# Fills of the scratch regions issued inside SyncE's second-stage loop, and a new order of VectorE's and the first tile's steps

**Profiler page.** How to read it: one execution, slowest core, us unless ns; L and a number is a source line. 1 busy time by engine, 2 the same in 40 slices (tenths; PEclk the granted TensorE clock), 3 DMA queues, 4 the chain that set the end, 5 groups by cost and what they waited for, 6 DMA issues and landing times.

```text
span 609.1 us, 15623 instructions
## 1 busy us (share of the span) xinstructions
PE 505.0 (83%) x3810; PEld 467.5 (77%) x3810; DVE 514.0 (84%) x2176; ACT 332.1 (55%) x812; POOL 331.7 (54%) x375
## 2 busy tenths in 40 slices
PE   1858888888888884108999999999999999999992
PEld 0647666677666673008999999999999999999992
DVE  5599889989998888606988999989889989998982
ACT  4757476777775652004555555555555555555550
POOL 3024142755767777473555555555555565555554
PEclk9988799999997886557999999999999999999997
DMA  7944833444311111596776777787777787777720
GB/s 225 238 122 135 265 105 91 147 121 134 115 42 49 56 51 54 147 256 187 222 224 198 221 212 218 240 235 234 218 214 238 222 235 221 210 213 231 202 81 1
DMA packets 92200, 104.00 MB, mean 171 GB/s; under 512 B 14035, under 2 KB 63469, under 8 KB 92112
## 3 DMA queue, kind: packets, MB, share of 16 engines
q1 hardware_dynamic: 79168, 80.27, 46.4%
q0 software_dynamic: 11216, 21.44, 10.7%
q10 hardware_dynamic: 1728, 1.29, 0.9%
HBM read 79.90 MB, written 26.56 MB: 175 GB/s over the span
## 4 chain that ended last, share of the span: by engine, by line
DVE 64%; issue 14%; PE 9%; DVEq 4%; DMA 2%; POOL 2%; ACT 2%; POOLq 1%; ACTq 0%; SPq 0%
DVE xn L1102 8%; DVE with_low L1110 8%; DVE plus_low L1130 8%; DVE with_both L1115 7%; DVE xt_lo L1094 5%; DVE pre L775 5%; PE ps_h L1175 4%; DVE st L792 3%; DVE st L712 2%; DVE result L1135 2%; DVEq L1115 2%; DVE pay_early L783 2%; ACT xn L583 1%; POOL scratch L551 1%; DVEq L1110 1%
## 5 line engine op out<-in xcount | busy, mean ns | idle before, releaser
L566 POOL DMA_INDIRECT out<-result,out_at x182 | 183.3, 1007 | 142.4 <-DVE result L1135 112.2
L1271 PE MATMUL ps_y<-w_all,gel 128*128 x1456 | 177.0, 275 | 0.0
L1271 PEld LDWEIGHTS ps_y<-w_all,gel 128*128 128x128 f32 x1456 | 170.0, 192 | 0.0
L682 ACT ACTIVATE gel<-ps_hid,w_s 128x256 f32<-128x256 f32 x364 | 143.0, 475 | 32.4 <-PE ps_hid L1262 31.4
L551 POOL DMA_INDIRECT scratch<-pay_early,rows_at x80 | 82.0, 1025 | 105.7 <-issue 54.9
L675 ACT ACTIVATE xt_hi<-ps_xt 128x256 fp32r<-128x256 f32 x91 | 35.0, 385 | 139.7 <-PE ps_xt L1248 136.2
L1260 PE MATMUL ps_hid<-xt_hi,w_s 128*128 128x256 f32 x364 | 110.6, 304 | 0.0
L1261 PE MATMUL ps_hid<-xt_lo,w_s 128*128 128x256 f32 x364 | 102.9, 283 | 0.0
L1262 PE MATMUL ps_hid<-xt_hi,w_s 128*128 128x256 f32 x364 | 102.7, 282 | 0.0
L1115 DVE SCALAR_TENSOR_TENSOR with_both<-b_rows,pay_c,with_low 128x128 f32<-128x128 f32 x182 | 56.0, 349 | 25.9 <-DVE with_low L1110 25.9
L1175 PE MATMUL ps_h<-w_c,xt 128*128 128x256 f32 x256 | 71.8, 431 | 0.0
(11 more groups left out here) (169 smaller groups left out, 716.6 us busy)
## 6 DMA issues: line engine op xcount, KB each, us to landing
w_s<-w_dram SPq DMA_DIRECT2D x182, 257.0 KB
pay_c<-scratch SPq DMA_DIRECT2D x91, 133.0 KB
xs<-in_x SPq DMA_DIRECT2D x32, 256.0 KB, 3.5
adjs<-in_adj SPq DMA_DIRECT2D x32, 256.0 KB, 3.9
out<-result,out_at POOLq DMA_INDIRECT x182
scratch<-zeros POOLq DMA_DIRECT2D x16, 133.0 KB, 4.8
w_dram<-w_block POOLq DMA_DIRECT2D x1, 2056.0 KB, 9.3
scratch<-pay_early,rows_at POOLq DMA_INDIRECT x80
```

The costliest lines, as they stand in the source:

```text
L566: pool.indirect_dma_start(out_rows, bass.IndirectOffsetOnAxis(out_at[:, t % OUT_RING, s:s + 1], 0), result[:, t % OUT_RING, s], None, boun ...
L682: last = nc.scalar.activation(gel[:, t % 2, HC * i + c], ps_hid[:, t % 2, i, c], ACT.Gelu, bias=bias[:, c:c + 1])
L1271: last = nc.tensor.matmul(ps_y[t % 2][:, s, i], gel[:, t % 2, HC * i + c, s * P:s * P + P], w2_all[:, c, bass.ds(e * P, P)], start=c == 0, ...
```

**Old kernel.**

| what | value |
|---|---|
| VectorE (DVE) busy, whole span | 514.0 us (84%) |
| TensorE (PE) busy, whole span | 505.0 us (83%) |
| first stage, 60 to 180 us: DVE busy | 112.23 of 120 us |
| second stage, 300 to 500 us: PE busy | 199.68 of 200 us |
| PE busy between 250 and 275 us | 1.17 of 25 us |
| SyncE's issue of one row load, at 322.57 us | 0.33 us |
| SyncE's issue of two weight loads, at 323.16 us | 0.91 us |
| SyncE's next row load after that | 325.96 us |

**Computes.**

```
x = x + relu(LN(x) @ W_upd + mean over neighbours(LN(x) @ W_msg) + bias)   # 128 graphs, 128 nodes, 128 features
p = softmax(LN(x) @ gate_w + gate_b)                                       # 8 experts
cw = top-2 of p, at their experts, 0 elsewhere                             # not renormalised
x = x + sum over e of cw[:, e] * (gelu(LN(x) @ W1[e] + b1[e]) @ W2[e] + b2[e])
```

**Change tried.** SyncE issues all 28 fills: 4 where it issued 4, and the others inside its second-stage loop, fill t + 4 behind the loads of tile t. ScalarE and GpSimd issue none. Tiles 0, 1 and 2 to 3 become three norm groups in place of two. The projection of tile 0 and the copies of its result come ahead of the turn of tile 1 and its copy, and the weights are centred one round later. VectorE's order inside a round changes: steps that depend on the one before (degrees, norms, routes) get statistics or other wide steps between them, and in rounds that end no route group three route steps come earlier.

```diff
@@ -37,7 +37,7 @@
 W1_ROW = 2 * H + HC
 
 
-NORM_GROUPS = [1, 3] + 7 * [4]
+NORM_GROUPS = [1, 1, 2] + 7 * [4]
 ROUTE_GROUPS = [1, 1, 2] + 5 * [4] + 4 * [2]
 SIZES = sorted(set(ROUTE_GROUPS))
 MOST = 4 * G
@@ -56,8 +56,7 @@
 SHARES = {1: [27], 2: [18, 27], 3: [9, 18, 27], 4: [9, 18, 27, 27]}
 
 
-SP_FILLS = 4
-ACT_FILLS = 12
+FILL_AHEAD = 4
 
 ROWS_AHEAD = 3
 ROWS_RING = 8
@@ -390,10 +389,6 @@
             at = NP * sum(G * m + 1 for m in SIZES if m < n)
             return goes_on[:, at:at + NP * (G * n + 1)]
 
-        def fill(engine, at, p):
-            engine.dma_start(scratch[bass.ds(at, SLOTS)].rearrange("(q s) c -> q (s c)", s=SUB), zeros[:])\
-                  .then_inc(filled[p], 16)
-
         @block.sync
         def _(sp):
             def load_x(k):
@@ -433,12 +428,16 @@
             for k in range(TILES - X_RING + ADJ_RING, TILES):
                 load_adj(k)
 
+            def fill(p):
+
+                if p < NP:
+                    at = sp.value_load(fill_row[0:1, p:p + 1], min_val=0, max_val=NP * REGION - SLOTS)
+                    sp.dma_start(scratch[bass.ds(at, SLOTS)].rearrange("(q s) c -> q (s c)", s=SUB), zeros[:])\
+                      .then_inc(filled[p], 16)
 
             sp.wait_ge(fill_ready, 1)
-            _, at = nc.values_load_multi_w_load_instructions(
-                fill_row[0:1, 0:SP_FILLS], engines=[mybir.EngineType.SP], min_val=0, max_val=NP * REGION - SLOTS)
-            for p in range(SP_FILLS):
-                fill(sp, at[p], p)
+            for p in range(FILL_AHEAD):
+                fill(p)
 
             planned = {}
 
@@ -471,10 +470,13 @@
             sp.wait_ge(scattered, 16 * GRAPHS)
             for t in range(W1_RING):
                 load_rows(t)
+            for t in range(W1_RING):
+                fill(t + FILL_AHEAD)
             for t in range(W1_RING, PTILES):
                 read_plan(t)
                 load_rows(t)
                 load_w1(t)
+                fill(t + FILL_AHEAD)
 
             for i in range(OUT_RING):
                 sp.wait_ge(out_stored[i], 32 * len(range(i, PTILES, OUT_RING)))
@@ -552,14 +554,6 @@
                                                 None, bounds_check=NP * REGION - 1, oob_is_err=False)\
                             .then_inc(scattered, 16)
 
-            pool.wait_ge(fill_ready, 1)
-            for first_p in range(ACT_FILLS, NP, 8):
-                _, at = nc.values_load_multi_w_load_instructions(
-                    fill_row[0:1, first_p:first_p + 8], engines=[mybir.EngineType.Pool],
-                    min_val=0, max_val=NP * REGION - SLOTS)
-                for i in range(8):
-                    fill(pool, at[i], first_p + i)
-
             for t in range(PTILES):
                 pool.wait_ge(result_ready, t + 1)
                 for s in range(SUB):
@@ -631,12 +625,15 @@
 
             for k in range(-STATS_AHEAD, TILES + 1):
                 powers_of = takes_powers(k)
+                if k == -1:
+                    keep_h(0, 0)
+                    keep_h(0, 1)
                 if inside(k + 2) and k + 2 > 0:
                     keep_xt1(k + 2)
                 if powers_of is not None and not TAKES_LATE[powers_of]:
                     take_powers(powers_of)
                     take_second_power(powers_of)
-                if inside(k + 1):
+                if inside(k + 1) and k >= 0:
                     keep_h(k + 1, 0)
                     keep_h(k + 1, 1)
                 if inside(k):
@@ -648,8 +645,8 @@
                 if norm_ends(k) is not None:
                     first_guess(norm_ends(k))
                 if k == -STATS_AHEAD:
-
                     normalise(0)
+                if k == 1 - STATS_AHEAD:
                     keep_xt1(0)
                 if ends(ROUTE_GROUPS, k) is not None:
                     second_guess(ends(ROUTE_GROUPS, k))
@@ -661,14 +658,6 @@
                     nc.scalar.activation(w1_block[:, :, 0:H], w1_raw[:], ACT.Copy).then_inc(w1_hi_ready, 1)
 
             nc.scalar.preload_act_table_set("gelu_and_others")
-            act.wait_ge(fill_ready, 1)
-            act.wait_ge(plan_consts, 1)
-            _, at = nc.values_load_multi_w_load_instructions(
-                fill_row[0:1, SP_FILLS:ACT_FILLS], engines=[mybir.EngineType.Activation],
-                min_val=0, max_val=NP * REGION - SLOTS)
-            for p in range(SP_FILLS, ACT_FILLS):
-                fill(act, at[p - SP_FILLS], p)
-
             def round_xt(t):
                 act.wait_ge(xt_done, t + 1)
                 wait(act, hid_done, 2 * (t - 1))
@@ -964,52 +953,57 @@
                             route(routed, step)
                             step += 1
 
+                def routes_early(count):
+
+                    if second_dev is None:
+                        routes(count)
+
                 degrees(k, 1)
+                row_statistics(early, 0)
+                degrees(k, 2)
+                row_statistics(early, 1)
+                degrees(k, 3)
                 first_norm(norm_dev, 6)
-                degrees(k, 2)
-                first_norm(norm_dev, 7)
-                degrees(k, 3)
-                row_statistics(early, 0)
+                second_norm(second_dev, 6)
+                routes_early(1)
                 if inside(k):
                     mean_messages(k)
-                first_norm(norm_dev, 8)
-                row_statistics(early, 1)
+                first_norm(norm_dev, 7)
+                second_norm(second_dev, 7)
+                routes_early(1)
                 if inside(k):
                     graph_output(k)
+                first_norm(norm_dev, 8)
+                second_norm(second_dev, 8)
+                row_statistics(early, 2)
                 first_norm(norm_dev, 9)
-                second_norm(second_dev, 6)
-                row_statistics(early, 2)
+                second_norm(second_dev, 9)
+                routes_early(1)
+                output_statistics(k, 0)
                 first_norm(norm_dev, 10)
-                second_norm(second_dev, 7)
-                row_statistics(early, 3)
-                second_norm(second_dev, 8)
-                row_statistics(late, 0)
-                row_statistics(late, 1)
-                output_statistics(k, 0)
-                second_norm(second_dev, 9)
-                row_statistics(late, 2)
-                row_statistics(late, 3)
+                routes(1)
                 output_statistics(k, 1)
                 routes(1)
+                row_statistics(early, 3)
+                routes(1)
+                for g in range(G):
+                    row_statistics(late, g)
+                output_statistics(k, 2)
+                routes(1)
                 first_norm(norm, 1)
-                routes(1)
                 first_norm(norm, 2)
                 first_norm(norm, 3)
-                routes(1)
-                output_statistics(k, 2)
+                output_statistics(k, 3)
                 routes(1)
                 first_norm(norm, 4)
-                output_statistics(k, 3)
-                routes(1)
-                first_norm(norm, 5)
-                routes(1)
                 second_norm(second, 1)
                 second_norm(second, 2)
                 second_norm(second, 3)
+                first_norm(norm, 5)
                 second_norm(second, 4)
                 routes(1)
                 second_norm(second, 5)
-                if k == 1 - STATS_AHEAD:
+                if k == 2 - STATS_AHEAD:
                     centre_weights()
                 routes(ROUTE)
 
@@ -1217,9 +1211,12 @@
                                  skip_group_check=True).then_inc(place_done, 1)
 
             for k in range(-STATS_AHEAD, TILES + 1):
+
+                if k == -1:
+                    project(0)
                 if inside(k + 2):
                     turn_xn1(k + 2)
-                if inside(k + 1):
+                if inside(k + 1) and k >= 0:
                     project(k + 1)
                 if inside(k):
                     turn_x2(k)
```

**Predicted.** VectorE was taken to set the first stage's pace, with TensorE the next limit and busy nearly all the second stage. The sum was 611 - 9 - 4 - 1 - 3 + 1 = 595 us, between 582 and 604.

**Effect.** The edit cost 2.3% of the run time.

The changed kernel takes 624.87 us (624.23 to 626.73, 4 runs) against 611.45 us of the kernel before in the same session: ratio 1.0231, 95% interval 1.0196 to 1.0266. It is 13 us slower, where 16 us faster was forecast. The profiled execution has a span of 622.9 us, against 609.1 us.

A forecast was written before the change was run, and what follows sets the result against it.

The forecast's parts named there:

- SyncE has room for one fill in its round: Second stage: SyncE's issues (0.33 and 0.91 us of 3.4 us) leave room for one fill; 1 us added for first fills.
- The other side named in the forecast: Reordering gains nothing as TensorE's chain takes over; fills delay 24 tiles' row loads 0.5 us each: 617 us; slower, chance 0.06.
- VectorE's new order saves 9 us: First stage: wide steps between dependent ones save about 0.1 us each, 11 to 17 us over 28 rounds, counted as 9.
- The crossing between the stages gains 4 + 1 us: Between stages: eight fills leaving take 4 us off GpSimd's 5.67 us stall; GpSimd's sixteen leaving speeds first row load 1 us.
- The start gains 3 us: Kernel start: tile 1's norm no longer waits for statistics of tiles 2 and 3, ahead of normalising at 13.59 us; 3 us.

**Why the prediction was wrong.**

The main cause of the loss is SyncE's own instruction time. In the kernel before, ten of its rounds (one for each tile) in the second stage took 3.51 us on average, with no wait in them that the trace shows, and TensorE needs 3.5 us for a tile: even the shortest of them (3.24 us) left only some 0.25 us. A fill costs SyncE 1.11 us, one register load for the address and one DMA issue, and the plain round became 4.35 us, with a mean of 4.73 us over the twenty rounds with a fill. Row loads came late, TensorE idled, and the second stage took 21.3 us longer. Twenty rounds at 1.22 us more are 24.4 us; an estimate from the timelines is that row loads issued ahead of their use covered the rest. With the same transfers issued by ScalarE the kernel took 603.42 us instead of 624.87 us, with more data moved per us; and the kernel before, given two register loads per round on SyncE that nothing uses, took 629.01 us.

- SyncE has room for one fill in its round, and 1 us is added for the first fills that row loads wait for: this is the step that failed. The forecast took the issues that the timeline shows (0.33 us for the rows, 0.91 us for the weights) for all that SyncE does, and the gap to the next row load for idle time. The gap was work: SyncE reads three words of the tile's plan (the place of its rows and its two experts) into registers there, about 1.5 us in each round, and the timeline lists no register instruction. The term was worth 21 us, not 1 us.
- The other side named in the forecast was that fills hold up the row loads of 24 tiles by 0.5 us each (it gave 617 us; 611 + 12 - 5 is 618). The place and the direction were right. Its mechanism, loads waiting for a fill to land, was not it: in the changed kernel SyncE's only wait between 272 and 372 us was 0.7 us for ScalarE, and with the same waits for the same fills, but issued by ScalarE, the second stage took 335.1 us against 334.7 us before.
- VectorE's new order saves 9 us: it saves nothing. Alone it gave 611.74 us, ratio 1.0008 (0.9987 to 1.0029). The pairs did close up, from 0.32 to 0.20 us a step where statistics lie between. But norm and route steps that need ScalarE's results moved ahead of the work that had hidden ScalarE's time. In the changed kernel VectorE waits 9.6 us between 60 and 180 us, against 4.2 us before, and 6.9 us over the last seven tiles, against 2.0 us: 10.3 us more in all, about what the closed pairs could have saved. Of these waits 13.4 us are for ScalarE, against 2.8 us before. With the order alone the two stretches have 8.6 and 7.3 us. That these waits alone took the gain is read from the traces; no run has the order without them.
- The crossing between the stages gains 4 + 1 us: this held. From the counts to the first rows, the kernel before took 274.44 - 247.92 = 26.5 us and the changed one 266.90 - 245.37 = 21.5 us. GpSimd's stall fell from 5.67 to 3.22 us and the first row load from 4.11 to 2.41 us. In all runs with the fills at their old places the crossing took 25.9 to 26.5 us, in the other two with the fills moved 20.9 and 22.8 us.
- The start gains 3 us, because the norm of tile 1 no longer waits for tiles 2 and 3: the size held, but not by this mechanism, so that part was luck. The degrees of the first tile come at 17.88 us instead of 21.23 us, and the kernel with all changes of the first stage and the fills at their old places took 607.79 us, 3.3 us less than the kernel before beside it. But tile 1 was normalised at 13.45 us instead of 13.59 us: its norm was ready some 3 us earlier, and ScalarE still ran the logarithm for tiles 2 and 3 first, which waited 1.90 us for VectorE. What came earlier was the projection of tile 0, moved ahead of the turn of tile 1: it started at 11.25 us instead of 16.19 us. This is read from the traces; no run separates the two edits.

With SyncE's term at 21 us lost and VectorE's at nothing, the forecast's other terms give 611 - 4 - 1 - 3 + 21 = 624 us.

The Trainium skill, "DMA: Bandwidth & Descriptors", section "Issuing engines are not separate DMA queues", says that issuing from several engines saves only the sequencer's time to start the DMAs, usually small beside the transfer. The runs agree with the first half: between 624.87 and 603.42 us the same fills were issued by another engine. On the second they differ: that time was 1.11 us beside a fill that landed in 2.8 us (median in the changed kernel), not small, and in twenty rounds of an engine without room it made the loss.

The Trainium skill, "Perfetto Trace Analysis", section "What "DMA-bound" means", says that a kernel bound by the DMA sequencer shows the issuing engine's track as solid DMA slices. This trace differs: slices were 1.60 of 4.35 us in a round that SyncE set; the rest was register instructions for the most part.

**What to carry to other kernels.**

Before giving an engine one more DMA per round, compare the time of its whole round, where it waits for nobody, with the pace of the loop, not its visible issues: a queue that reads addresses into registers can be full with gaps between its DMAs, and an idle register load put into the loop tests it without moving a byte. Give the new issue to the engine that has slack in that loop, here ScalarE (14 of 25 us busy). When steps are reordered to close gaps between dependent ones, check what each moved step waits for on other engines: here VectorE's waits grew by 10.3 us, about what the closed gaps could have saved.

**What was not expected of the hardware.**

- Register loads are not small beside DMA issues on SyncE. Two loads that nothing used lengthened a round by 1.11 us, as much as a load and the issue of a 133 KB DMA together. The load of the three words of a tile's plan took 0.68 us, and each word a further 0.15 us in the instruction behind it; the load of a fill's single address took 0.28 us.
- In some rounds the issue of the two weight loads took 1.1 to 2.1 us instead of 0.91 us, with and without fills (1.76 us at 288.42 us in the kernel before). This is 0.24 us of the 0.38 us by which the mean round with a fill (4.73 us) is longer than the plain one (4.35 us). No run here shows the reason.
- The DMA engines carried 262 GB/s at a share of 0.89 in the second stage with TensorE full, where the kernel before moved 217 GB/s at 0.75 (300 to 325 us): there was room for the fills' bytes.
